# The down projection by Strassen's seven products, streamed and interleaved with the next block

## The diff under test

Per block the down projection is a product of a 512 by 3072 matrix (tokens by hidden) and a 3072 by 1024 matrix. Both are cut in 2 by 2 halves, and Strassen's seven products take the place of the eight: 7 products x 2 token tiles x 12 matmuls of the old size, 168 in all. VectorE makes the five sums of the hidden halves (hidden_sums), and adds each product into one or two of the four result quarters (down_vector), 24 additions per block in place of 8. The seven weight matrices, 1536 KB each, lie in DRAM (s_wm); VectorE makes the five that are sums in the first block (weight_sums), from raw weights that come in six pieces. They are then loaded again for every block into two buffers, each load behind the product that used the buffer. Products 0 and 1 run between two blocks, 2 to 6 inside the next block's gate and up phase, after hidden tiles 0, 2, 4, 5 and 7. In the last block of a layer all seven run at its end. The normalization for the convolution moves along with the products.

```diff
+NM = 7
+M_HID = (0, 1, 4, 6, 2, 3, 5)
+M_POSTS = (2, 1, 2, 2, 1, 2, 2)
+M_AFTER = {0: 2, 2: 3, 4: 4, 5: 5, 7: 6}
+HK = NHT // 2
+NPOST = 2 * sum(M_POSTS)
...
@@ -90,13 +103,14 @@
     def place(self):
         self.w = {"g": self.at("wg_sb", NHT * DIM, BF16, 17408),
-                  "u": self.at("wu_sb", NHT * DIM, BF16, 66560),
-                  "d": self.at("wd_sb", NHT * DIM, BF16, 115712)}
-        self.hid = self.at("hid", NHT * 512, BF16, 164864)
-        self.xb = [self.at("xb0", 4 * DIM, BF16, 203776), self.at("xb1", 4 * DIM, BF16, 189440)]
-        self.lnout = [self.at(f"lnout{i}", DIM, BF16, 197632 + 2048 * i) for i in range(3)]
-        self.res = [self.at(f"res{i}", 512, F32, 197632 + 2048 * i) for i in range(3)]
-        self.ln = self.at("ln", 4 * DIM, BF16, 211968)
+                  "u": self.at("wu_sb", NHT * DIM, BF16, 66560)}
+        self.hid = self.at("hid", 7 * HK * 256, BF16, 115712)
+        self.wm = [self.at(f"wm{i}", HK * 512, BF16, 158720 + 12288 * i) for i in range(2)]
+        self.wx = [self.at(f"wx{i}", HK * 512, BF16, off) for i, off in enumerate((17408, 29696, 66560))]
+        self.xb = [self.at("xb0", 4 * DIM, BF16, 211968), self.at("xb1", 4 * DIM, BF16, 183296)]
...
                     self.cast_weight(g, "u", grp)
         g.wait_ge(self.th_out, 16 * NGRP)
-        self.cast_weight(g, "u", WCH - 1)
-        self.load_x(g, 1)
-        for q in range(WCH):
-            self.cast_weight(g, "d", q)
+        for n in range(NPIECE):
+            if n == 1:
+                g.wait_ge(s["tr"], 64)
+            if n >= 2:
+                g.wait_ge(self.wm_made, 5 * (n - 1))
+                g.wait_ge(self.wm_out[n % 2], 16 * NM * (n // 2))
+            g.dma_start(out=self.raw[n % 2][:, 0:4 * DIM].rearrange("p (r c) -> p r c", r=2),
+                        in_=self.w_h["d"].rearrange("p (r c) -> p r c", r=2)[:, :, 2 * DIM * n:2 * DIM * (n + 1)]
+                        ).then_inc(self.raw_in[n % 2], 16)
+            if n == 1:
+                self.cast_weight(g, "u", WCH - 1)
+                self.load_x(g, 1)
         for i in range(2, NBLK):
-            g.wait_ge(s["x1_out"], 64 * (i - 1))
-            g.wait_ge(s["l2"], 4 * (i - 1))
-            self.load_x(g, i)
+            for pr in (0, 1):
...
+    def load_wm(self, sy, tag, i, m):
+        buf, sem, _ = self.wm_at[tag, i, m]
+        sy.dma_start(out=buf[:, :], in_=self.s_wm[m, :, :]).then_inc(sem, 16)
+    def made(self, sy, tag, i, m):
+        sy.wait_ge(self.fs[tag]["down"], 2 * (NM * i + m + 1))
+    def posts(self, i, m, tt):
+        return NPOST * i + 2 * sum(M_POSTS[:m]) + M_POSTS[m] * (tt + 1)
+    def m_bank(self, i, m, tt):
+        return self.pb[4 + 2 * ((NM * i + m) % 2) + tt][:, :]
     def ffn_sync(self, sy, tag):
...
+            for b in (0, 1):
+                sy.wait_ge(self.wm_out[b], 16 * NM * NPIECE // 2)
+        else:
             sy.wait_ge(self.c_i2, I2E * NGRP)
             self.load_x2(sy, 0)
             self.transposes(sy, tag, 0)
...
+            for piece in range(4):
+                sy.wait_ge(self.x2_out[piece], 16 * NGRP)
             self.load_x2(sy, 1)
...
+            for m in (0, 1):
+                self.load_wm(sy, tag, 0, m)
+        for i in range(1, NBLK + 1):
+            b = i - 1
+            last = i == NBLK
+            if not last:
+                self.transposes(sy, tag, i)
+                for m in (2, 3):
+                    self.made(sy, tag, b, m - 2)
+                    self.load_wm(sy, tag, b, m)
             if f1 and i == 1:
                 n = NHT * DIM // WCH
...
+                for k in "gu":
                     for q in range(WCH):
                         sy.wait_ge(self.w_in[k][q], 16)
                         sy.dma_start(out=self.s_w[k][:, q * n:(q + 1) * n], in_=self.w[k][:, q * n:(q + 1) * n]
                                      ).then_inc(self.w_dump, 16)
...
+    def store_wm(self, sy, n):
+        raw = self.raw[n % 2][:, 0:4 * DIM].rearrange("p (r k h c) -> p r h k c", r=2, k=2, h=2)
+        new = self.raw[n % 2][:, 4 * DIM:].rearrange("p (k c) -> p k c", k=2)
+        to = self.s_wm[:, :, 1024 * n:1024 * (n + 1)].rearrange("m p (k c) -> m p k c", k=2)
+        sy.wait_ge(self.raw_in[n % 2], 16 * (n // 2 + 1))
+        for m, what in ((6, raw[:, 0, 0]), (2, raw[:, 1, 1])):
+            sy.dma_start(out=to[m], in_=what).then_inc(self.wm_out[n % 2], 16)
+        sy.wait_ge(self.wm_made, 5 * (n + 1))
+        for m in (0, 1):
+            sy.dma_start(out=self.s_wm[m, :, 1024 * n:1024 * (n + 1)], in_=self.wm[m][:, 1024 * n:1024 * (n + 1)]
+                         ).then_inc(self.wm_out[n % 2], 16)
+        for m, what in ((5, new), (3, raw[:, 0, 1]), (4, raw[:, 1, 0])):
+            sy.dma_start(out=to[m], in_=what).then_inc(self.wm_out[n % 2], 16)
...
@@ -417,6 +558,9 @@
             t.wait_ge(self.c_z, I1E * NGRP)
             t.wait_ge(self.c_x2, I2E * NGRP)
         for i in range(NBLK):
+            if i:
...
-                    ins = t.matmul(pd[k % 4][:, :], hid[:, hc, tt * P:(tt + 1) * P],
-                                   wd[:, hc, dh * 512:(dh + 1) * 512], start=(hc == 0), stop=(hc == NHT - 1))
-                ins.then_inc(s["down"], 1)
+                if i and ht in M_AFTER:
+                    self.down_tensor(t, tag, i - 1, M_AFTER[ht])
+        for m in range(NM):
+            self.down_tensor(t, tag, NBLK - 1, m)
+    def down_tensor(self, t, tag, i, m):
+        s = self.fs[tag]
+        hid = self.hid.rearrange("p (a k s) -> p a k s", a=7, k=HK)
+        buf, sem, count = self.wm_at[tag, i, m]
+        wm = buf.rearrange("p (k d) -> p k d", k=HK)
+        t.wait_ge(sem, count)
+        if m == 0:
+            t.wait_ge(s["hid"], NHT * i + HK)
+        for tt in (0, 1):
+            if m >= 2:
+                t.wait_ge(s["ev"], self.posts(i, m - 2, tt))
+            elif i:
+                t.wait_ge(s["ev"], self.posts(i - 1, m + 5, tt))
+            for k in range(HK):
+                if m == 1 and tt == 0 and k in (0, HK - 1):
+                    t.wait_ge(s["comb"], HK * i + (HK - 1 if k == 0 else HK))
+                ins = t.matmul(self.m_bank(i, m, tt), hid[:, M_HID[m], k, tt * P:(tt + 1) * P], wm[:, k, :],
+                               start=(k == 0), stop=(k == HK - 1))
+            ins.then_inc(s["down"], 1)
...
+    def weight_sums(self, v, n, which):
+        raw = self.raw[n % 2][:, 0:4 * DIM].rearrange("p (r k h c) -> p r h k c", r=2, k=2, h=2)
+        new = self.raw[n % 2][:, 4 * DIM:].rearrange("p (k c) -> p k c", k=2)
+        w11, w12, w21, w22 = raw[:, 0, 0], raw[:, 0, 1], raw[:, 1, 0], raw[:, 1, 1]
+        m0, m1 = (self.wm[m][:, 1024 * n:1024 * (n + 1)].rearrange("p (k c) -> p k c", k=2) for m in (0, 1))
+        if which == 0:
+            v.wait_ge(self.raw_in[n % 2], 16 * (n // 2 + 1))
+            if n >= 2:
+                v.wait_ge(self.wm_out[n % 2], 16 * NM * (n // 2))
+            v.tensor_sub(m0, w12, w22).then_inc(self.wm_made, 1)
+            v.tensor_add(m1, w11, w12).then_inc(self.wm_made, 1)
+            v.tensor_sub(new, w21, w11).then_inc(self.wm_made, 1)
+        else:
+            v.wait_ge(self.wm_made, 5 * n + 3)
+            v.tensor_add(w12, w11, w22).then_inc(self.wm_made, 1)
+            v.tensor_add(w21, w21, w22).then_inc(self.wm_made, 1)
+    def hidden_sums(self, v, tag, i, k, st):
+        s = self.fs[tag]
+        h = self.hid.rearrange("p (a k s) -> p a k s", a=7, k=HK)[:, :, k, :]
+        v.wait_ge(s["hid"], NHT * i + HK + k + 1)
+        v.tensor_add(h[:, 4:6, :], h[:, 0:2, :], h[:, 2:4, :])
+        st.up(v.tensor_add(h[:, 6, :], h[:, 0, :], h[:, 3, :]))
+        v.wait_ge(self.vs, st.n)
+        v.tensor_sub(h[:, 1:3, :], h[:, 1:3, :], h[:, 0:4:3, :]).then_inc(s["comb"], 1)
+    def down_vector(self, v, tag, i, m):
+        s = self.fs[tag]
+        f1 = tag == "f1"
+        x = self.xb[i % 2]
+        c = 0.5 * SCALE * SCALE
+        for tt in (0, 1):
+            up, low = ([x[:, tile * DIM + 512 * half:tile * DIM + 512 * (half + 1)] for half in (0, 1)]
+                       for tile in (tt, tt + 2))
+            p12, p22, p11, p21 = self.part[tt], self.part[2 + tt], self.part[4 + tt], self.part[tt]
+            P_ = self.m_bank(i, m, tt)
+            v.wait_ge(s["down"], 2 * (NM * i + m) + tt + 1)
+            before = self.posts(i, m, tt) - M_POSTS[m]
+            def add(out, sign, to):
+                v.scalar_tensor_tensor(out, P_, sign * c, to, ALU.mult, ALU.add).then_inc(s["ev"], 1)
+            if before:
+                v.wait_ge(s["ev"], before)
+            if m == 0:
+                if not f1 and i:
+                    v.wait_ge(s[f"o{tt}"], 32 * i)
+                add(p12[:, :], 1, up[1])
+                if not f1 and i:
+                    v.wait_ge(s[f"o{2 + tt}"], 16 * i)
+                add(p22[:, :], 1, low[1])
+            elif m == 1:
+                add(p22[:, :], 1, p22[:, :])
+            elif m == 2:
```

(187 more changed lines are left out.)

124 lines of the change are left out of this document (51 added, 73 removed).

## What the kernel has to compute

```python
x = x + 0.5 * ffn(layernorm(x), w_gate, w_up, w_down)
x = x + long_convolution(layernorm(x), t)      # rfft of length 2n, product, irfft
x = x + 0.5 * ffn(layernorm(x), w_gate, w_up, w_down)

def ffn(x, w_gate, w_up, w_down):              # integer weights times 1/127
    gate = x @ wg.T                            # 1024 -> 3072
    up = x @ wu.T                              # 1024 -> 3072
    return (silu(gate) * up) @ wd.T            # 3072 -> 1024
```

## Baseline

| | before |
|---|---|
| device time, median of 3 runs (lowest to highest) | 4973.77 us (4864.8 to 5068.66) |
| the profiled execution's own time | 4820.39 us |
| its span on the slowest core | 4818.6 us |
| TensorE busy (share of the span) | 4589.7 us (95%) |
| VectorE busy | 1626.7 us (34%) |
| ScalarE busy | 846.9 us (18%) |
| down matmuls (L448), both layers | 6144, 1331.3 us busy |
| share of TensorE in the chain that ended last | 92% |
| HBM traffic, mean over the span | 66 GB/s |
| granted TensorE clock, mean of each core | 0.966 to 0.969 |

### Profiler output for the unedited kernel

How to read it: one execution, slowest core, us unless ns; L and a number is a source line. 1 busy time by engine, 2 the same in 40 slices (tenths; PEclk the granted TensorE clock), 3 DMA queues, 4 the chain that set the end, 5 groups by cost and what they waited for, 6 DMA issues and landing times.

```text
span 4818.6 us, 68377 instructions; the slowest of 8 cores (4803.0 to 4818.6 us)
## 1 busy us (share of the span) xinstructions
PE 4589.7 (95%) x27904; PEld 2339.0 (49%) x27904; DVE 1626.7 (34%) x2916; ACT 846.9 (18%) x1185; POOL 67.0 (1%) x80
## 2 busy tenths in 40 slices
PE   4689999999999999999899869999999999999999
PEld 3554444444444444444788734444444444444444
DVE  4543333333333333333566632222222222222221
ACT  2421111111111111111565511111111111111111
POOL 0000000000000000000000000000000000000000
PEclk7689999999999999999898879999999999999999
DMA  9665321111111111112455541111111111111100
GB/s 185 170 136 143 85 36 36 36 36 36 36 36 36 33 32 33 32 33 86 155 160 162 168 157 36 36 35 36 36 36 36 35 36 36 36 36 36 36 27 18
DMA packets 323938, 312.81 MB, mean 65 GB/s; under 512 B 273328, under 2 KB 273584, under 8 KB 314544
## 3 DMA queue, kind: packets, MB, share of 16 engines
q1 hardware_dynamic: 306544, 230.84, 16.5%
q0 software_dynamic: 17088, 77.60, 8.5%
HBM read 190.96 MB, written 127.93 MB: 66 GB/s over the span
## 4 chain that ended last, share of the span: by engine, by line
PE 92%; DVE 2%; DMA 2%; SPq 1%; ACT 1%; issue 1%; DVEq 0%; ACTq 0%; POOLq 0%
PE pair L448 28%; PE pair L429 27%; PE pair L436 27%; PE pair L467 3%; SPq L236 1%; PE pair L508 1%; PE pair L528 1%; PE pair L509 1%; ACT yh L756 1%; PE pair L399 1%; PE pair L400 1%; PE pair L491 1%; PE pair L492 1%; PE pair L386 1%; DMA s_that<-tX 0%
## 5 line engine op out<-in xcount | busy, mean ns | idle before, releaser
L429 PE MATMUL pair<-xnT,wg_sb 128*128 128x512 bf16 x6144 | 1454.2, 380 | 43.7 <-DMA xnT<-ln 40.9
L436 PE MATMUL pair<-xnT,wu_sb 128*128 128x512 bf16 x6144 | 1452.6, 379 | 0.0
L448 PE MATMUL pair<-wd_sb,hid 128*128 128x512 bf16 x6144 | 1331.3, 379 | 0.0
L636 DVE TENSOR_TENSOR hid<-hid,pair 128x512 bf16<-128x512 bf16 x768 | 528.5, 688 | 1707.7 <-PE pair L436 1684.5
L744 ACT ACTIVATE hid<-pair 128x512 bf16<-128x512 f32 x768 | 458.7, 597 | 3491.3 <-PE pair L429 3480.8
L429 PEld LDWEIGHTS pair<-xnT,wg_sb 128*128 128x128 bf16 x6144 | 601.4, 98 | 770.4 <-issue 47.3
L436 PEld LDWEIGHTS pair<-xnT,wu_sb 128*128 128x128 bf16 x6144 | 601.7, 98 | 726.4 <-issue 2.7
L448 PEld LDWEIGHTS pair<-wd_sb,hid 128*128 128x128 bf16 x6144 | 601.2, 98 | 724.9
L670 DVE SCALAR_TENSOR_TENSOR res<-pair,xb 128x512 f32<-128x512 f32 x128 | 88.6, 692 | 575.6 <-PE pair L448 575.6
L658 DVE SCALAR_TENSOR_TENSOR xb<-pair,xb 128x512 bf16<-128x512 f32 x128 | 88.5, 692 | 480.8 <-PE pair L448 480.8
L467 PE MATMUL pair<-f_sb,win 64*64 64x96 bf16 x2048 | 137.7, 280 | 16.1 <-DMA win<-s_win 14.7
(11 more groups left out here) (46 smaller groups left out, 1677.1 us busy)
## 6 DMA issues: line engine op xcount, KB each, us to landing
out<-res SPq DMA_DIRECT2D x128, 256.0 KB, 2.0
s_that<-tX SPq DMA_DIRECT2D x8, 3072.0 KB, 10.8
T<-s_that SPq DMA_DIRECT2D x32, 768.0 KB, 4.4
xb<-xw POOLq DMA_DIRECT2D x16, 1024.0 KB, 11.2
s_x<-xb SPq DMA_DIRECT2D x64, 256.0 KB, 2.3
x<-s_x POOLq DMA_DIRECT2D x8, 2048.0 KB, 9.7
s_x<-x POOLq DMA_DIRECT2D x32, 512.0 KB, 6.3
xb<-s_x SPq DMA_DIRECT2D x16, 1024.0 KB, 5.8
```

The lines of the kernel that those rows point to most:

```text
L429: ins = t.matmul(pg[q][:, :], wg[:, ht, c, :], xt[:, c, :], start=(c == 0), stop=(c == NCH - 1))
L436: ins = t.matmul(pu[q][:, :], wu[:, ht, c, :], xt[:, c, :], start=(c == 0), stop=(c == NCH - 1))
L448: ins = t.matmul(pd[k % 4][:, :], hid[:, hc, tt * P:(tt + 1) * P], wd[:, hc, dh * 512:(dh + 1) * 512], start=(hc == 0), stop=(hc == NHT - 1))
L636: v.tensor_mul(h, h, self.pb[2 + ht % 2][:, :]).then_inc(s["hid"], 1)
```

## Forecast, written ahead of the run

TensorE was taken to bound both feed-forward layers; -166 + 30 + 25 = -111 us (2.3% of 4820 us). From the 4974 us median the likeliest time was 4800 us, below 4974 - 111 because the profiled execution was shorter; range 4680 to 4930 us.

## Measured

New time over old: 0.9893, so faster.

| | before | after |
|---|---|---|
| device time, median (lowest to highest) | 4920.33 us (4864.8 to 5068.66) | 5166.07 us (4814.71 to 5581.53) |
| the profiled execution's own time | 4820.39 us | 4820.04 us |
| ratio after to before, 95% interval | | 0.9893 (0.9862 to 0.9925) |
| TensorE busy | 4589.7 us (95%) | 4442.4 us (92%) |
| VectorE busy | 1626.7 us (34%) | 2385.3 us (50%) |

The kernel became 1.1% faster, some 52 us; the forecast was 111 us.

A forecast was written before the change was run, and what follows sets the result against it.

The forecast's parts named there:

- -166 us for 768 matmuls, all on the path: Down phases of both feed-forward layers: 24 of 192 matmuls fewer in each of 32 blocks, about -166 us.
- VectorE stays off the path, with a lag of 2 to 3 us that the two PSUM buffers cover: VectorE, each block: 25 us more work in about 119 us, from 34% busy, would not delay TensorE.
- 1 us of stall in each of 30 seams, +30 us: Between two blocks: transposes and product 2's weights should just fit, with 1 us of stall allowed per seam, +30 us.
- the tightest place in the table of times: Seam between blocks: product 2's weights land at about 13.6 us and are needed at 13.9 us, nothing to spare.
- Weight sums +10 us: First blocks: the weight sums wait for their raw pieces, +10 us.
- The load of product 4 behind eight weight stores, +15 us: First blocks: product 4's load queues behind eight weight stores, whose like took up to 51.5 us to land, +15 us.

## Review

### Why the prediction was wrong

The main cause of the small gain: in the first feed-forward layer the gain was eaten by waits that came with the change, about 122 us against the 82.8 us that its 384 removed matmuls are worth. That layer went from 2006.4 to 2046.2 us, while the second layer, with the same products but without the second normalization and the making of weights, went from 1991.6 to 1909.0 us. The largest part sits in VectorE's order: the normalization for the convolution waited for small stores of x1 that stood in the DMA queue behind a 1536 KB weight load. With the stores issued ahead of the load, and nothing else changed, blocks 2 to 14 of the first layer fell from 122.7 to 119.4 us each and the layer by 53 us. The forecast of 111 us was too high because its term for VectorE was nothing, its two terms for the first blocks were too small, and the start of the convolution had no term; that its 30 us for the seams were not needed hid part of this.

- **"-166 us for 768 matmuls, all on the path".** The size was right: the second layer alone gained 82.6 us for its 384. That all of it stays depended on the other terms.
- **"VectorE stays off the path, with a lag of 2 to 3 us that the two PSUM buffers cover".** This step failed. The busy time was forecast well: the three operations on hidden halves take 425 + 285 + 426 ns = 1.14 us per hidden tile (forecast 1.0 to 1.2), an addition 0.69 us. What was missing is that VectorE does not only work but waits in its order, and what for. The prediction added busy times and never followed the store of x1 through its queue. It landed in 9.1 us instead of 2.3. VectorE stood up to 7.2 us for it on core 5, against a slack of 5.2 us between the end of an up projection and the matmul that takes its buffer again, and the wait was followed by VectorE's own 1.6 us for the normalization and the next product. Blocks 2 to 14 lost 3.6 us each, 13 x 3.6 = 47 us, and 3.3 us of each came back with the stores issued first.
- **"1 us of stall in each of 30 seams, +30 us".** Measured: next to none. The loads land in 7.4 us (forecast 7.2), the transposes issue in 5.2 us where 6.2 had been counted, and the blocks of the second layer take 119.2 us, 0.1 us more than their matmuls; the core with the most waits for streamed weights in that layer stood 3.8 us in all of it. The worry went to the tightest place in the table of times, and the loss was at another.
- **"Weight sums +10 us".** Right place, too small: block 0 lost 34.0 us where the kernel before lost 3.8, so +30 us. The raw down weights come as six pieces through two buffers, each piece loaded, summed, stored in seven parts and only then replaced. Leaving out the sums gave 7.4 us; leaving them out together with both changes of order, which come behind block 0, left 23 us of loss, and leaving out the pieces too gave 18.4 us more. So the length of the chain costs it: VectorE waited 33.7 us for pieces to arrive with the sums (core 5), and 18.9 us for the last ones to be stored without them (core 7).
- **"The load of product 4 behind eight weight stores, +15 us".** Right mechanism, under-sized: block 1 lost 29.7 us, and with these stores issued behind the load 24 us of it came back.
- **The start of the convolution** was not in the sum. The stretch from the last product to the first matmul of the convolution grew from 12.9 to 27.4 us. In the new kernel the last product completes two token tiles at once, whose statistics, normalization, store and reload follow. The traces show where it went: from the last product to the end of the normalization VectorE takes 13.7 us (core 5) instead of 6.3 (core 4 before), the store of the last tile lands in 4.0 us instead of 3.0, and its reload in 8.9 us instead of 5.0. No run changed it.
- **The forecast time** (4800 us, range 4680 to 4930) was taken down from a median of 4974 us. The median of the new kernel, 5166 us, lies outside; two of its executions took 5512 and 5582 us, the two others 4815 and 4820 us. That these two lie near 4800 us is luck: from the 4865 and 4867 us of the two shortest executions of the kernel before, a gain of 111 us would have led to some 4755 us. The wrong step that counts is the difference: -111 us forecast, some -52 us measured.

The ledger of the first layer: -82.8 + 30 (block 0) + 30 (block 1) + 47 (blocks 2 to 14) + 1 (block 15) + 14.5 (start of the convolution) = +39.7 us; measured +39.8 us. With -82.6 us in the second layer, -2.9 us in the convolution and +8.3 us in the setup the whole is -37 us by medians over cores. The setup scatters by more than that: it takes 275 to 337 us on the cores of one execution of the changed kernel, and 273 to 331 us in the run without pieces. In the one profiled execution of the kernel before it takes 281 to 290 us, but that kernel's core spans reach from 4791 to 4873 us in the later executions that are compared here, so that it seems to scatter too; whether the change adds to it stays open. On core 5 of the changed kernel the first four transposes were issued over 108.6 us, on core 0 over 68.5, in the kernel before over 50.9 and 62.4. The late start of core 5 (337 us) is why the slowest cores of before and after have the same span (4818.6 and 4818.5 us) in the two profiles, while the ratio over executions is 0.989.

That a store waits for the bytes ahead of it fits the Trainium skill, "DMA: Bandwidth & Descriptors", section "Queues, rings and completion order": the DMAs that the sync engine issues share one row of rings, whose descriptors each DMA engine consumes in order. By that rule a 256 KB store issued 0.65 us behind a 1536 KB load cannot land much before that load does, and the trace agrees: the store landed in 9.1 us behind it, and in 3.4 us ahead of it.

### What to carry to other kernels

When a change streams large transfers through a queue, list every small transfer on that queue that some engine waits for, and issue it ahead of them: here two reorderings took 78 us off the first layer, more than the whole change had brought. Check an engine's lag by its waits in order, not by its busy share: VectorE was 50% busy and still held TensorE in nearly every block of the first layer. And cost a one-time preparation by the length of its chain through its buffers, since here, with VectorE's sums taken off the chain, the wait only moved to the stores at its end.

### What the runs showed of the hardware

A short wait of TensorE can cost more than its length. In a block of the first layer in which TensorE stood 2.75 us for VectorE's product, the eight matmuls after it took 3.05 us from start to next start instead of 1.73. The granted clock of that core around it (us; TensorE, weight loads, VectorE, ScalarE, GpSimd busy; granted clock, DMA share, GB/s):

```profile
1116.00:1117.00 1.00, 0.00 (x0) 0.00 (x0) 0.23 (x1) 0.45 (x1) 0.00 (x0) 1.00 0.07 15
1117.00:1118.00 1.00, 0.00 (x0) 0.00 (x0) 1.00 (x3) 0.00 (x0) 0.00 (x0) 0.91 0.00 0
1118.00:1119.00 1.00, 0.49 (x2) 0.25 (x3) 0.96 (x2) 0.00 (x0) 0.00 (x0) 0.50 0.54 108
1119.00:1120.00 1.00, 1.00 (x4) 0.34 (x3) 0.00 (x0) 0.00 (x0) 0.00 (x0) 0.50 1.14 258
1120.00:1121.00 1.00, 1.00 (x3) 0.30 (x2) 0.00 (x0) 0.00 (x0) 0.00 (x0) 0.50 0.71 139
1121.00:1122.00 1.00, 1.00 (x6) 0.45 (x5) 0.17 (x1) 0.00 (x0) 0.00 (x0) 0.89 0.16 34
```

The clock fell from 2.4 to 1.2 GHz (granted 1.00 to 0.50) at the end of the wait and came back 3 us later: about 1.3 us on top of a loss of 2.9 us. It is not so after every wait. In blocks 2 to 14 of the eight cores TensorE idled 103 times at this place, 1.0 to 4.3 us. After 55 of these waits (2.2 to 4.3 us) the next 16 matmuls took 1.7 us longer than at the full clock, after the other 48 (1.0 to 3.7 us) they did not, so the length of the wait does not decide it here. Of the 3.6 us that a block lost, idle time is 2.7 us and the slow clock 0.9 us. The Trainium skill, "TensorE: Matmul & The Clock Gate", section "HAM oscillation — how this bites in real kernels", tells of a like pattern, a kernel that waits for a load in every step and starts each next step at the slow clock. The trace agrees in part: here the wait is for VectorE, and the clock was slow behind 55 waits of 103.

The doubled DMA traffic (660.62 MB against 312.81) did not slow the matmuls: in the second layer they followed one another at 0.2157 us as before.
